# Graph layers on one core: the one-hots of two sums move from GpSimd to VectorE, and index columns are copied one per gather

## What was changed

In the first two sums GpSimd builds no one-hots; VectorE builds all eight of a group, and the semaphores and columns for the others are gone. The indices of a group are no longer copied in pairs of groups, 16 columns at once. Behind each gather of a group GpSimd copies one index column of the next group, and a group's first column is copied just before the group's own gathers and waited for. The third stage's gathers keep the old form, under the name `gather_halving`.

```diff
+                def index(u, s, g):
+                    nc.gpsimd.tensor_copy(
+                        index_slot[:, s, g:g + 1],
+                        src_i[:, bass.ds(u * (ring * GROUP) + (s * GROUP + g), 1)]).then_inc(pool_step, 1)
+
+                def landed(u, s):
+                    pool.wait_ge(gathered[s], u * (16 * GROUP) + (uses(n, s) * 16 * GROUP))
...
-                def gather(u, s, ends, kept=False, hot_of=None):
-                    if s % 2 == 0:
-                        pool.wait_ge(pool_step, u * (ring // 2) + (s // 2 + 1 + step.n))
-                    elif not ends:
-                        indices(u + (s + 1) // ring, (s + 1) % ring)
+                def gather(u, s, ends):
+                    ahead = u + (s + 1) // ring, (s + 1) % ring
                     pool.wait_ge(slot_used[s], u + (uses(n, s) + 1))
-                    if hot_of:
-                        hot_ready(*hot_of)
+                    index(u, s, 0)
+                    pool.wait_ge(pool_step, u * (ring * GROUP) + ((s + 1) * GROUP + step.n))
+                    if not ends:
+                        landed(*ahead)
                     pool.sem_inc(slot_claimed, 1)
                     for g in range(GROUP):
                         nc.gpsimd.indirect_dma_start(
                             rows_of_slot(s)[:, g, :], None, table,
                             bass.IndirectOffsetOnAxis(ap=index_slot[:, s, g:g + 1], axis=0),
                         ).then_inc(gathered[s], 16)
-                        if hot_of and g % (GROUP // HOT_ITEMS) == GROUP // HOT_ITEMS - 1:
-                            hot(hot_of[1], g // (GROUP // HOT_ITEMS))
-                            if g == GROUP - 1:
-                                hot_columns(hot_of[0] + (hot_of[1] + 1) // ring, (hot_of[1] + 1) % ring)
+                        if g + 1 < GROUP and not ends:
+                            index(*ahead, g + 1)
...
# TensorE, in both sums
-                            if g == GROUP - HOT_ITEMS and n < HOT_STAGES:
-                                pe.wait_ge(hot_made, u * (SLOTS * HOT_ITEMS) + ((s + 1 + n * GROUPS) * HOT_ITEMS))
...
# VectorE, in both sums
-                    m = GROUP - HOT_ITEMS if n < HOT_STAGES else GROUP
                     vec.tensor_tensor(
-                        onehot[:, z, 0:m], ps[:, SHARE_BANK:SHARE_BANK + 1, IOTA_AT:IOTA_AT + P].broadcast_to([P, m, P]),
-                        block_dst[:, bass.ds(first, m)].unsqueeze(2).broadcast_to([P, m, P]),
+                        onehot[:, z], ps[:, SHARE_BANK:SHARE_BANK + 1, IOTA_AT:IOTA_AT + P].broadcast_to([P, GROUP, P]),
+                        block_dst[:, bass.ds(first, GROUP)].unsqueeze(2).broadcast_to([P, GROUP, P]),
                         ALU.is_equal)
```

More of the change, by code:

```diff
@@ L44 @@
 H1, H2, H3 = 8, 1, 4
-HOT_ITEMS = 2
 UB = 5
@@ L338, in graph_layers @@
         weighted_made = sem("weighted_rows_made")
-        hot_made, hot_known = sem("sum_onehots_made"), sem("sum_columns_known")
-        hot_slot = sb("hot_slot", [P, 2, HOT_ITEMS])
         logits_made, logits_t, ends_made, ends_t, stitched, carried, numer_made, shares_in, factor_in, factor_made = (
@@ L418, in graph_layers @@
         HALF = GROUPS // 2
-        HOT_AHEAD, HOT_STAGES = 2, 2
         HALVED = GROUP // 2
@@ L768, in multiplied @@
                     pool.wait_ge(pair_read, u * (2 * SLOTS) + (2 * s + 3))
[L770 to L805, removed]
@@ L807, in gather @@
-                def gather(u, s, ends, kept=False, hot_of=None):
-                    if s % 2 == 0:
-                        pool.wait_ge(pool_step, u * (ring // 2) + (s // 2 + 1 + step.n))
-                    elif not ends:
-                        indices(u + (s + 1) // ring, (s + 1) % ring)
-                    pool.wait_ge(slot_used[s], u + (uses(n, s) + 1))
[L816 to L820, removed]
-                    if hot_of:
-                        hot_ready(*hot_of)
+                def gather(u, s, ends):
+                    ahead = u + (s + 1) // ring, (s + 1) % ring
+                    pool.wait_ge(slot_used[s], u + (uses(n, s) + 1))
+                    index(u, s, 0)
+                    pool.wait_ge(pool_step, u * (ring * GROUP) + ((s + 1) * GROUP + step.n))
+                    if not ends:
+                        landed(*ahead)
@@ L828, in gather @@
                         ).then_inc(gathered[s], 16)
-                        if hot_of and g % (GROUP // HOT_ITEMS) == GROUP // HOT_ITEMS - 1:
-                            hot(hot_of[1], g // (GROUP // HOT_ITEMS))
-                            if g == GROUP - 1:
-                                hot_columns(hot_of[0] + (hot_of[1] + 1) // ring, (hot_of[1] + 1) % ring)
-                        if kept and g % 2:
-                            halve(u - 1, s, g // 2)
+                        if g + 1 < GROUP and not ends:
+                            index(*ahead, g + 1)
                 def loose(s):
@@ L848, in loose, with gather_halving @@
                         ).then_inc(gathered[s], 16)
-                if n < HOT_STAGES:
-                    for s in range(ring):
[L852 to L862, removed]
+                def gather_halving(u, s, ends, kept=False):
+                    if s % 2 == 0:
+                        pool.wait_ge(pool_step, u * (ring // 2) + (s // 2 + 1 + step.n))
+                    elif not ends:
+                        indices(u + (s + 1) // ring, (s + 1) % ring)
+                    pool.wait_ge(slot_used[s], u + (uses(n, s) + 1))
+                    if kept:
+                        pool.wait_ge(values_stored[s], u * 16)
+                        multiplied(u - 1, s)
+                    pool.sem_inc(slot_claimed, 1)
+                    for g in range(GROUP):
+                        nc.gpsimd.indirect_dma_start(
+                            rows_of_slot(s)[:, g, :], None, table,
+                            bass.IndirectOffsetOnAxis(ap=index_slot[:, s, g:g + 1], axis=0),
+                        ).then_inc(gathered[s], 16)
+                        if kept and g % 2:
+                            halve(u - 1, s, g // 2)
@@ L863, in gathers @@
+                if n == 2:
+                    indices(0, 0)
+                    for s in range(ring):
+                        gather_halving(0, s, False)
                     with nc.gpsimd.Fori(0, turns - 1) as u:
                         for s in range(ring):
[L865 to L878, removed]
+                            gather_halving(u + 1, s, False, True)
+                    for s in range(rest):
+                        gather_halving(turns, s, s + 1 == rest, True)
@@ L882, in gathers @@
                             halve(TURNS - 1, s, g)
-                step.add(GROUPS // 2)
+                    step.add(GROUPS // 2)
+                else:
+                    for s in range(ring):
+                        loose(s)
+                    step.add(-ring * GROUP)
+                    landed(1, 0)
+                    for g in range(1, GROUP):
+                        index(1, 0, g)
+                    with nc.gpsimd.Fori(0, turns - 1) as u:
+                        for s in range(ring):
+                            gather(u + 1, s, False)
+                    for s in range(rest):
+                        gather(turns, s, s + 1 == rest)
+                    step.add(ITEMS)
             gathers(0, tab_feat1, "node1")
@@ L1150, in group_sums @@
                     for g in range(GROUP):
-                        if g == GROUP - HOT_ITEMS:
-                            pe.wait_ge(hot_made, c * (SLOTS * HOT_ITEMS) + (s + 1) * HOT_ITEMS)
                         if g % 4 == 0:
@@ L2083, in build @@
                         dve.wait_ge(sum_mm, c * CHUNK_COUNT + (0, CREDIT - 1, CREDIT + GROUP // QUAD, CREDIT + 2 * GROUP // QUAD)[g])
-                    m = GROUP - HOT_ITEMS
                     vec.tensor_tensor(
-                        onehot[:, z, 0:m], ps[:, SHARE_BANK:SHARE_BANK + 1, IOTA_AT:IOTA_AT + P].broadcast_to([P, m, P]),
-                        block_dst[:, bass.ds(c * CHUNK + g * GROUP, m)].unsqueeze(2).broadcast_to([P, m, P]),
+                        onehot[:, z], ps[:, SHARE_BANK:SHARE_BANK + 1, IOTA_AT:IOTA_AT + P].broadcast_to([P, GROUP, P]),
+                        block_dst[:, bass.ds(c * CHUNK + g * GROUP, GROUP)].unsqueeze(2).broadcast_to([P, GROUP, P]),
                         ALU.is_equal)
```

## What the kernel has to compute

```python
feat = (h @ fc_w.T).reshape(n, heads, out_feats)
e = leaky_relu(el[src] + er[dst], 0.2)
ex = exp(e - segment_max(e, dst)[dst])
a = ex / segment_sum(ex, dst)[dst]
rst = segment_sum(feat[src] * a[..., None], dst, num_segments=n)
```

## Baseline

| what | value |
|---|---|
| time, median of 3 runs | 2811.78 us (2810.38 to 2812.33) |
| profiled execution: time, span | 2812.4 us, 2810.6 us |
| granted TensorE clock, mean | 0.721 |
| busy: PE, DVE, POOL | 1699.5, 1497.5, 1550.7 us |
| 600 to 700 us (first sum): PE, DVE, POOL busy | 49.16, 53.05, 75.57 us |
| 1300 to 1400 us (second sum): PE, DVE, POOL busy | 54.86, 28.79, 76.06 us |
| L825, gathers of the two feature tables in the ring | 704, mean 980 ns |
| L791, one-hots on GpSimd | 208, mean 635 ns |
| L784, copies of their columns | 104, 183 to 189 ns |
| share of L825 in the chain that ended last | 33% |

### Profiler output for the unedited kernel

One profiled execution on the slowest core, in us unless ns is written; L12 is line 12 of the kernel. 1 busy time (PEld: TensorE's weight loads), 2 busy tenths in 40 slices (PEclk: granted clock), 3 DMA queues, 4 the chain that ended last, 5 costly groups with the idle time before them and its releaser, 6 DMA issues.

```text
span 2810.6 us, 31480 instructions
## 1 busy us (share of the span) xinstructions
PE 1699.5 (60%) x7573; PEld 1199.9 (43%) x7574; DVE 1497.5 (53%) x2438; ACT 406.0 (14%) x809; POOL 1550.7 (55%) x1989
## 2 busy tenths in 40 slices
PE   3844554545446944445554557947777777569965
PEld 1433333333324644333333334435555445457743
DVE  3245564645545388422222226635555555679978
ACT  0100000000001200000000002433333333210112
POOL 0083677777760088477777771078888888400000
PEclk8855676766768955676667668967777777779965
DMA  0363233333320255223222221299999999667611
GB/s 25 104 143 98 75 87 87 89 87 87 89 79 28 76 158 149 66 86 88 86 86 87 87 87 39 102 281 296 296 298 298 296 294 300 227 219 269 239 34 59
DMA packets 217766, 399.04 MB, mean 142 GB/s; under 512 B 32450, under 2 KB 154491, under 8 KB 211067
## 3 DMA queue, kind: packets, MB, share of 16 engines
q0 software_dynamic: 73216, 219.89, 25.8%
q1 hardware_dynamic: 144507, 178.71, 20.8%
HBM read 327.27 MB, written 71.20 MB: 142 GB/s over the span
## 4 chain that ended last, share of the span: by engine, by line
POOL 40%; PE 19%; issue 17%; DVE 12%; DMA 8%; SPq 1%; POOLq 1%; DVEq 1%; ACT 0%; ACTq 0%
POOL row_space L825 33%; DMA arena<-rows_block_dst 6%; PE ps L1069 5%; POOL arena L791 4%; POOL arena L763 3%; PE ps L1230 3%; PE ps L1156 2%; DVE arena L1848 2%; PE ps L946 2%; PE ps L1207 2%; DVE arena L1651 1%; PE ps L1251 1%; PE ps L1083 1%; DVE arena L1739 1%; PE ps L1209 1%
## 5 line engine op out<-in xcount | busy, mean ns | idle before, releaser
L825 POOL DMA_INDIRECT row_space<-tab_feat,index_slot x704 | 689.7, 980 | 283.5 <-issue 207.7
L1069 PE MATMUL ps<-arena 128*128 128x257 f32 (+1 forms) x1664 | 499.2, 465 | 283.6 <-POOL arena L791 243.7
L1069 PEld LDWEIGHTS ps<-arena 128*128 128x128 f32 x1664 | 379.7, 236 | 402.9 <-issue 330.0
L825 POOL DMA_INDIRECT row_space<-tab_kv,index_slot x416 | 397.7, 956 | 99.2 <-issue 97.7
L1156 PE MATMUL ps<-arena 128*128 128x265 f32 x832 | 273.8, 491 | 149.9 <-POOL arena L791 61.9
L1840 DVE TENSOR_TENSOR arena<-ps,block_dst 128x768 f32<-128x768 f32 (+1 forms) x104 | 113.4, 1090 | 419.5 <-PE ps L1069 415.2
L1019 PE MATMUL ps<-acc,arena 128*128 x832 | 318.6, 549 | 0.0
L1156 PEld LDWEIGHTS ps<-arena 128*128 128x128 f32 x832 | 195.8, 244 | 211.4 <-issue 169.1
L1848 DVE TENSOR_TENSOR arena<-row_space,ps 128x2048 f32<-128x2048 f32 x104 | 236.8, 2277 | 0.0
L1019 PEld LDWEIGHTS ps<-acc,arena 128*128 128x128 f32 x832 | 217.1, 273 | 45.9
L1348 ACT COPY acc<-ps 128x265 f32<-128x265 f32 (+2 forms) x75 | 28.2, 377 | 1333.7 <-PE ps L1069 737.4
(11 more groups left out here) (321 smaller groups left out, 2419.3 us busy)
## 6 DMA issues: line engine op xcount, KB each, us to landing
item_v<-row_space SPq DMA_DIRECT2D x52, 1024.0 KB, 7.4
row_space<-item_v SPq DMA_DIRECT2D x52, 1024.0 KB, 4.8
arena<-rows_block_dst SPq DMA_DIRECT2D x156, 128.0 KB
row_space<-tab_feat,index_slot POOLq DMA_INDIRECT x832, 2.8
arena<-rows_src_low SPq DMA_DIRECT2D x52, 128.0 KB
arena<-rows_type SPq DMA_DIRECT2D x52, 128.0 KB
row_space<-tab_kv,index_slot POOLq DMA_INDIRECT x416
arena<-in_x_t SPq DMA_DIRECT2D x50, 128.0 KB, 2.2
```

The costliest lines, as they stand in the source:

```text
L825: nc.gpsimd.indirect_dma_start(rows_of_slot(s)[:, g, :], None, table, bass.IndirectOffsetOnAxis(ap=index_slot[:, s, g:g + 1], axis=0),).th ...
L1069: last = nc.tensor.matmul(ps[:, SUM_BANKS:2 * SUM_BANKS][:, bass.ds(bs[g], 1), 0:width].rearrange("p a d -> p (a d)"), onehot[:, s % 2, g, ...
```

## Expected

GpSimd's gather groups were taken to bound the first two sums: 7 x 1.36 + 2.0 = 11.5 us, 0.5 us less, over 88 groups 44 us, minus about 10, leaving about 33 us: 2779 us, range 2752 to 2822.

## Timing with the edit

Faster: a run takes 3.0% less time than it did.

The kernel now takes 2727.2 us (2726.0 to 2728.33, 8 runs) against 2811.3 us (2810.16 to 2812.67, 8 runs): ratio 0.9701, 95% interval 0.9690 to 0.9712, so 84 us or 3.0% less. The profiled execution took 2721.96 us, 5 us less than the median; its span is 2720.2 us, the mean granted TensorE clock 0.737 (0.721 before).

A forecast was written before the change was run, and what follows sets the result against it.

The forecast's parts named there:

- The main cause: First two sums: GpSimd sets the pace; without its one-hots a group takes 11.5 us, not 12.02, 44 us less.
- VectorE and TensorE have room for it: First two sums: VectorE, half then a quarter busy, takes back some 0.3 us a group of one-hots off the path.
- the price of a gather with its copy: GpSimd's group: a gather with an unwaited one-column copy takes 0.19 + 0.17 + 0.97 us, given as 1.36 us.
- a deduction of 10 us: GpSimd's loop: about 10 us off the gain for copies' address work, more instructions to fetch and copies stretched by VectorE.
- a longer step at the group's edge: GpSimd, between groups: gather 0.97, copy 0.19 and the waits' address and count work 0.7 to 0.9, about 2.0 us.
- The prediction's way to the other side: GpSimd's copies: unhidden address work, 1.5 us or more a gather, group 12.5 us, kernel about 2855 us; chance of slower 0.22.
- TensorE's wait for the one-hots: Second sum: TensorE's wait for GpSimd's two one-hots, 181.7 us in 400 us, was claimed to lie off the path.

## Afterwards

### Why the direction was right and the forecast gain too small

The prediction expected 33 us less (2811.78 to 2779 us); the kernel took 84 us less.

**The main cause, as forecast.** GpSimd's instruction stream sets both sums, and the change shortens it, because the two one-hots that leave it weigh more than the copies that come. In the second sum a group of eight gathers takes 11.28 us instead of 12.02 us, and 0.74 us times 88 groups is 65 us; read from the first to the last gather of the two sums it is 62.6 us, of 87.3 us found in the stages of the two profiles. Runs of the halves show which half it is: with the one-hots' move alone the kernel took 2608.2 us against 2815.4 us (ratio 0.9265), with the index copies alone 2901.4 us (ratio 1.0306). The one-hots' move is the whole gain; the index copies took 123 us of it back. That the direction was right is no luck: the mechanism was the one forecast.

**The step "VectorE and TensorE have room for it" held.** VectorE's one-hots of a group rose from 0.96 to 1.21 us. Of 300 us in the second sum it still spent 207.0 us waiting for gathers to land.

**The steps that failed.** Three terms of the sum were wrong, all to the same side: the price of a gather with its copy (by a slip of addition), a deduction of 10 us, and the starts and ends of the stages, which had no term. They are taken in turn.

**A gather with its copy was added up wrongly.** The prediction built a group from seven gathers with a copy behind each, and a longer step at the group's edge: 7 x 1.36 + 2.0 = 11.5 us. The edge was right (2.01 us). But its own parts of a gather with its copy, 0.19 us for the copy, 0.17 us for the gap and 0.97 us for the gather, make 1.33 us and not 1.36 us. The measured spacing is 1.32 to 1.33 us, with a gap of 0.15 us and some 0.01 us between a gather and its copy. With 1.33 us the group would have come to 11.3 us against 11.28 us measured. The slip alone is 0.21 us a group, 18 us in 88 groups: 44 us were forecast for the groups before the deduction, and 62.6 us measured.

**The 10 us taken off weren't there.** They stood for address work per copy, more instructions to fetch, and copies stretched by VectorE. The 352 gathers of a sum have 351 spacings. Before, a group in the second sum took 530.5 x 8 / 351 = 12.09 us overall, 0.07 us above the steady 12.02 us; after, 11.38 us, 0.10 us above 11.28 us. All these extras together grew by 0.03 us a group, about 3 us in 88 groups. The prediction's way to the other side was that the copies' address work would bring a gather with its copy to 1.5 us or more; it took 1.32 to 1.33 us.

**The largest miss was to price the steady group alone.** The sum had no term for the starts and ends of the two stages, and these gave 25 us. The prediction had said that TensorE's wait for the one-hots lies off the path. That holds while the gathers run, but not at a stage's edges, where GpSimd's one-hots and their waits stood on the path:

- *Starts, 10.7 us.* Before, the first ring gather stood behind a wait for the products that freed the one-hots' buffer; it came 9.8 and 11.0 us behind VectorE's first one-hots, and now 5.4 and 4.7 us. With this wait put back into the changed kernel the gathers again began 11.0 and 11.1 us behind, and the kernel took 2754.9 us, against some 2731 us on that chip without it. Half of these 24 us are the starts (12.0 us); of the rest 10.8 us came where the faster gather stream met the same wait inside the first sum, which the slower stream of before hardly did.
- *End of the second sum, 15.1 us.* Before, GpSimd built its two one-hots of a group only between the gathers of the group six later. When it issued the last gather (L825), at 1684.2 us, one-hots (L791) of the last groups were still to be built, and each pair waited for TensorE's products of an earlier group (L1069):

```profile
1684.23 0.95 POOL L825 DMA_INDIRECT row_space<-tab_feat,index_slot  x1 [0.30 <-issue]
...
1693.72 1.18 POOL L791 TENSOR_SCALAR arena<-iota_free,hot_slot 128x128 f32<-128x128 f32 x2 [4.24 <-PE ps L1069]
...
1697.19 1.18 POOL L791 TENSOR_SCALAR arena<-iota_free,hot_slot 128x128 f32<-128x128 f32 x2 [2.16 <-PE ps L1069]
...
1704.44 1.18 POOL L791 TENSOR_SCALAR arena<-iota_free,hot_slot 128x128 f32<-128x128 f32 x2 [2.16 <-PE ps L1069]
```

  This is the timeline of GpSimd in the kernel before; the last product started 27.1 us behind the last gather. Now VectorE handles each group as it lands, one group is left at the end, and it is 12.0 us. A run of the changed kernel in which VectorE consumed the second sum four groups late gave 26.5 us, and took 2744.3 us, 13 us more than the changed kernel's estimated 2731 us on that chip, with the gathers at an unchanged pace. In the first sum the end stayed (48.4 and 49.5 us). That sum works in chunks of four groups, whose logits wait for all four; that this hides the lag is an inference from the code, not tried.

Together: 18 us by the slip in the groups, 10 us deducted for next to nothing, 25 us of starts and ends not in the sum (10.7 and 14.0 us). These are 53 of the 54 us between the forecast 33 us and the 87.3 us read from the profiles. Without the slip the forecast would have been some 2760 us, inside its range but still 33 us too long.

**What remains open.** The edge of a group, 2.01 us, against 1.25 us for an edge of plain gathers, is where the copies cost most: 0.76 us of the 1.23 us between 11.28 us and the 10.05 us of the kernel without them. That this is the wait for a copy just issued, with the other waits' work queued behind it, is argued from the 0.83 us gap, against the 0.27 us gap that such a wait alone has in the early gathers; no run took the wait out while it kept the copy.

The Trainium skill's page "GPSIMD Engine Reference", section 2.1 (Instruction dispatch), says that an instruction's completion gates what waits on its semaphore and does not hold back the next Pool instruction. The traces agree: by the records of the kernel before, a GpSimd copy started at 1309.75 us while the one-hot ahead of it, started at 1309.17 us and 0.63 us long, had not ended. A gather that doesn't wait starts 0.15 us behind its copy, one that waits 0.27 us behind it in the early gathers and 0.83 us at the group's edge.

### What to carry to other kernels

Where one engine's instruction stream sets a loop, add up that stream from start to start of its instructions, not from their busy time, and price every small one: a 0.19 us copy cost 0.08 us between two gathers and, waited for, 0.19 us in front of an early gather (1.44 us from gather to gather, against 1.25 us). At a group's edge, where further waits stand behind it, the edge cost 0.76 us more. Copy or load what is needed in few wide instructions, well ahead, so that no wait stands directly behind its producer. And when work leaves an engine, follow its waits as well: what they held back at the start of a stage, and how many groups they left for its end, was worth 25 of the 87 us here.

### What the runs showed of the hardware that was not expected

- With the one-hots moved and the indices copied as before, the indirect gathers on GpSimd kept an even pace of 1.25 us (0.95 us and a gap of 0.30 us), over the edges of groups too. A short copy between two gathers goes mostly into that gap: 0.19 us of copy cost 0.08 us, with 0.97 us for the gather and a gap of 0.15 us.
- Copies in the loop, whose source column is a computed one, cost no more than those with a fixed one: 0.19 us, with 0.01 us behind the gather.
- One 128x128 one-hot took 0.62 us on GpSimd, while the two more in VectorE's batch of eight raised it from 0.96 to 1.21 us, 0.13 us each. The Trainium skill's page "GPSIMD Engine Reference", introduction, calls VectorE roughly 2x faster for elementwise arithmetic. Here a one-hot more costs VectorE nearly 5 times less, and the average of its batch of eight (0.15 us) is 4 times less; the batch and the form of the instruction differ too, so this is no ratio of the engines alone.
